# Copying the constant middle columns of the output on ScalarE instead of GpSimd, in a spectral filter fused with two 3x3 convolutions

## The chip, the cores and the metric

One Trainium2 chip; the kernel runs as one program on eight cores, each of which computes two of the sixteen images. The time is the device time of the slowest core in microseconds (us), the median of several runs.

## What is computed

The reference, cut to what matters (x is 16x64x128x128, float32):

```
# layer 0
x_ht = dht_2d(x)                                  # Hartley transform of each 128x128 image
out_ht[:, :, :20, :20] = compl_mul2d(x_ht[:, :, :20, :20], w1)      # 64 -> 64 channels
y = gaussian_smoothing_4d(dht_2d(out_ht) / (H * W))                 # batch, channel, row, column
y = y * (abs(fftfreq(W)) <= 0.25)                 # zeroes the image columns 33 to 95
# layer 1
o = prelu(bn1(conv3x3(bn0(y), w1)))
out = prelu(bn2(conv3x3(o, w2)) + y)
```

The mask zeroes a stretch of image columns in every row. Two convolutions reach two columns into that stretch, so in the output the columns from 36 to 93 of one row all have one value, and it depends on the channel and on the row alone, not on the image.

## The kernel before

A first stage reads the image data and its neighbours, transforms them and mixes the 64 channels (until about 180 us); it is untouched here. The second stage computes the two convolutions of each of the core's two images. Its 18 steps are numbered n = 0 to 17 here: n = 9b + g for image b and group g, B = 2 images of G = 9 groups, each group being four pairs of image columns. All engines run the same order of steps, each with its own queue, tied by semaphores:

- TensorE, step n: six matmuls of the second convolution, which need step n-1's evacuation; six more, which need `v_lo` of n+1 (and `v_lo_repeated` where g % 3 is 2), then `m12_full`; the lifting of the rows of group n+4 (L1172), the transposes of n+5 (L1148); then the other twelve matmuls (L1186) and the residual (L1211), which end with `conv_full`. In the second image groups n+4 and n+5 exist only up to n = 13 and n = 12.
- ScalarE, `step`: evacuates the middle products into `m12` (L628, needs `m12_full` of n and `pq_ready` of n-1), makes the negative part of n+4 (`neg_lift`, L598) and evacuates the transposed rows of n+5 (`zt_evac`, L589), writes three of the four pieces of step n-1 into `obuf` (`columns`, L604, needs VectorE's maximum `y3_ready`), at n = 10 and 13 repeats a piece of `v_lo` (L611), and rounds `v_f` of n+3 to `v_hi` (L617, at every third step also L619).
- VectorE: `lo` of n+2 (L859, `v_lo` = `v_f` - `v_hi`), `prelu1` of n+4 (L844), the fourth obuf piece of n-1 (L913), `sum2` (L877, needs `pq_ready` and `conv_full`), `pair_sums` (L852), and `final_sum` (L887, the maximum, into `y3`). From step n = 14 on its pieces and ScalarE's are two and two (`EVEN_FROM`). At n = 16 it copies two wrapped pieces (L977, L978), at n = 17 its sum and maximum are halved (L898, L906).
- GpSimd: `sums_and_differences` of n (L393 and L394, `pq` from `m12`), a `fill`, `transform` of n+4 (L383, L385, `v_f` from `act_f`), and at n = 9 and 12 a rest of the residual's rows (`yt_rest`, L305).

`obuf` holds both images' output. A `fill` copies the value of column 35 (MID0 - 1) of image 0 into columns 36 to 93 (MID0 to MID1 - 1) for a quarter of the rows of all 128 partitions (FILL = 4): 16 x 58 = 928 elements per partition. There are eight, one at each of the steps 9 to 16: four for image 0, then four for image 1, whose source is image 0's column 35 too. The first waits until ScalarE and VectorE have both written all columns of image 0. SyncE starts two stores of 512 KB for each filled quarter of image 0 (`mid_ready`). For image 1 the eight stores, four on SyncE and four on ScalarE's queue, start when all its fills (`last_mid_ready`) and all its columns are done.

Of the kernel before, what the change touches and what calls it, by code (L numbers as in the profile page):

```python
# [5 lines left out]
ACT = mybir.ActivationFunctionType  # L6
# [6 lines left out]
CORES, IMAGES, C, N, K = 8, 16, 64, 128, 20  # L13
# [62 lines left out]
G = 9  # L76
# [3 lines left out]
MID0, MID1 = 36, 94  # L80


LA = 4
# [22 lines left out]
FILL = 4  # L106

SCATTERED_BY_ACT, SCATTERED_BY_DVE = ((0, 0), (0, 1), (1, 0)), ((1, 1),)
SCATTERED_LAST_BY_ACT, SCATTERED_LAST_BY_DVE = ((0, 0), (0, 1)), ((1, 0), (1, 1))
EVEN_FROM = B * G - 4  # L110

# [10 lines left out]
def conv_seq_kernel(nc, x, wmix, wconv, pcol, prow, fwd, f2tab, cblur, ytab, lift, rowfun, ident, out):  # L124
    with ExitStack() as ctx:
        def sem(name):
            return ctx.enter_context(nc.semaphore(name))

        def sb(name, shape, dt=F32, stack=ctx):
            return stack.enter_context(nc.sbuf_tensor(name, shape, dt))  # L130
# [60 lines left out]
        obuf = sb("obuf", [128, B, C, N])  # L191
# [73 lines left out]
        cols_out = [sem(f"cols_out_{e}") for e in ("act", "dve")]  # L265
        mid_ready = sem("mid_ready")
        v_lo_repeated = sem("v_lo_repeated")
        stored = [sem(f"stored{s}") for s in range(B)]
        last_mid_ready = sem("last_mid_ready")
# [37 lines left out]
        def column_pieces(n, pieces):  # L307

            b, g = n // G, n % G
            e = 4 * g + 1  # L310
            for e0, ne in [(e, 4)] if g != 4 else [(e, 1), (e + 2, 2)]:
                w0 = 2 * e0 + 92 if e0 < EPAD else 2 * (e0 - EPAD - 1)
                q = (e0 - e) * N
                for half, par in pieces:
                    src = y3[par * C:(par + 1) * C, n % 2, q:q + ne * N].rearrange(
                        "p (e h) -> p e h", e=ne)[:, :, half * 64:half * 64 + 64]
                    dst = obuf[half * C:(half + 1) * C, b, :, w0 + par:w0 + par + 2 * ne - 1:2]
                    yield dst.rearrange("p h e -> p e h"), src, SIGN2[par * C:(par + 1) * C]
# [49 lines left out]
        def _(pool):  # L368
# [7 lines left out]
            def transform(j):  # L376


                pool.wait_ge(act_ready, j + 1)
                if j >= AR:  # L380
                    pool.wait_ge(v_lo_ready, j - AR + 1)
                a, v = act_f[:, j % AR], v_f[:, j % AR]
                pool.tensor_tensor(v[:, :, 0:4:3, :], a[:, :, 0:N].rearrange("p e (h s) -> p e s h", s=2),  # L383
                                   a[:, :, 2:2 + N].rearrange("p e (h s) -> p e s h", s=2), ALU.subtract)
                pool.tensor_tensor(v[:, :, 2, :], a[:, :, 2:2 + N:2], a[:, :, 1:1 + N:2],  # L385
                                   ALU.subtract).then_inc(v_ready, 1)

            def sums_and_differences(g):

                pool.wait_ge(m12_out, g + 1)  # L390
                if g > 0:
                    pool.wait_ge(y2_ready, g)
                pool.tensor_tensor(pq[:, :, 0], m12[:, :, 0], m12[:, :, 1], ALU.add)  # L393
                pool.tensor_tensor(pq[:, :, 1], m12[:, :, 0], m12[:, :, 1], ALU.subtract).then_inc(pq_ready, 1)  # L394
# [53 lines left out]
            def yt_rest(t):  # L448

                pool.wait_ge(yt_hi_ready, 3 * (B - 1) + t + 1)  # L450
                pool.wait_ge(v_ready, done)
                yt_second_part(pool, t).then_inc(yt_lo_by_pool, 1)
                pool.wait_ge(yt_lo_by_pool, t)

            def fill(b, part):


                if (b, part) == (0, 0):
                    for written in cols_out:
                        pool.wait_ge(written, G)  # L460
                rows = slice(part * C // FILL, (part + 1) * C // FILL)
                pool.tensor_copy(obuf[:, b, rows, MID0:MID1], obuf[:, 0, rows, MID0 - 1:MID0].to_broadcast(
                    [128, C // FILL, MID1 - MID0])).then_inc(last_mid_ready if b else mid_ready, 1)

            for j in range(LA, B * G + LA):
                sums_and_differences(j - LA)
                if 0 <= j - LA - G < 2 * FILL:
                    fill((j - LA - G) // FILL, (j - LA - G) % FILL)
                if j < B * G:
                    transform(j)  # L470
                done = min(j + 1, B * G)
                if j in POOL_YT_AT:
                    yt_rest(POOL_YT_AT[j])

        @block.scalar
        def _(act):
# [33 lines left out]
            for k in range(KH // 2):  # L510

                act.wait_ge(mix_full, k + 1)
                for p in range(2):
                    rows = slice(p * C, (p + 1) * C)
# [66 lines left out]
            def zt_evac(b, j):  # L581
                act.wait_ge(zt_full, G * b + j + 1)
                if j % G == 4:

                    act.activation(zt[:, 0:192], bank[0:3 * NP, TURN_BANK, 0:192], ACT.Copy)
                    act.activation(zt[:, 192:320], bank[0:3 * NP, TURN_BANK, 192:320], ACT.Copy, scale=0.0)
                    last = act.activation(zt[:, 320:512], bank[0:3 * NP, TURN_BANK, 320:512], ACT.Copy)
                else:
                    last = act.activation(zt[:, :], bank[0:3 * NP, TURN_BANK, :], ACT.Copy)  # L589
                last.then_inc(zt_out, 1)  # L590

            def yt_split(b, t):
                act.wait_ge(yt_out, 3 * b + t + 1)
                act.activation(yt_hi[:, 4 * t:4 * t + 4, :], yt[:, 4 * t:4 * t + 4, :], ACT.Copy).then_inc(yt_hi_ready, 1)

            def neg_lift(b, j):
                act.wait_ge(z1_full, G * b + j + 1)
                act.activation(neg1[:, :], bank[:, Z1_BANK, :], ACT.Relu, scale=-1.0).then_inc(neg1_ready, 1)  # L598

            def columns(n):  # L600

                act.wait_ge(y3_ready, n + 1)
                for dst, src, sign in column_pieces(n, SCATTERED_LAST_BY_ACT if n >= EVEN_FROM else SCATTERED_BY_ACT):
                    last = act.activation(dst, src, ACT.Copy, scale=sign)  # L604
                last.then_inc(cols_out[0], 1)

            def repeat_lo(n):


                act.wait_ge(v_lo_ready, n + 1)  # L610
                act.activation(v_lo[:, VS], v_lo[:, 0].bitcast(F32), ACT.Copy).then_inc(v_lo_repeated, 1)  # L611

            def hi(b, j):
                act.wait_ge(v_ready, G * b + j + 1)
                act.wait_ge(v1_ready, G * b + j + 1)
                at = 4 * (j % 3)
                last = act.activation(v_hi[:, at:at + 4], v_f[:, (G * b + j) % AR], ACT.Copy)  # L617
                if j % 3 == 0:
                    last = act.activation(v_hi[:, VS], v_f[:, (G * b + j) % AR, 0], ACT.Copy)  # L619
                last.then_inc(v_hi_ready, 1)  # L620

            def step(b, g, more):
                if g >= 0:
                    act.wait_ge(m12_full, G * b + g + 1)
                    if G * b + g > 0:

                        act.wait_ge(pq_ready, G * b + g)
                    act.activation(m12[:, :, :, :], bank[:, B_BANK, :].rearrange("p (e s h) -> p e s h", e=4, s=2),  # L628
                                   ACT.Copy).then_inc(m12_out, 1)
                if g + LA < more:  # L630
                    neg_lift(b, g + LA)
                if g + LA + 1 < more:
                    zt_evac(b, g + LA + 1)
                if G * b + g > 0 and g >= 0:
                    columns(G * b + g - 1)
                if g > 0 and (g + 2) % 3 == 0 and g + 2 < more:
                    repeat_lo(G * b + g + 2)
                if 0 <= g + HI < more:
                    if g >= 0:

                        act.wait_ge(conv_full, G * b + g + 1)
                        if G * b + g == 0:
                            act.wait_ge(kept, 1)
                    hi(b, g + HI)
                if g == 0:
                    yt_split(b, TURN_Y_AT[0])
                elif g in TURN_Y_AT and more > G:
                    yt_split(b + 1, TURN_Y_AT[g])
# [11 lines left out]
            for g in range(-LA, 0):  # L660
                z_evac(0, CONV1_FIRST[g])
                step(0, g, 2 * G)
                if g in (-2, -1):
                    yt_split(0, g + 2)
# [19 lines left out]
        def _(dve):  # L684
# [223 lines left out]
            def columns(b, g):  # L908

                n = G * b + g  # L910
                dve.wait_ge(y3_ready, n + 1 + (n == B * G - 1))
                for dst, src, sign in column_pieces(n, SCATTERED_LAST_BY_DVE if n >= EVEN_FROM else SCATTERED_BY_DVE):
                    last = dve.tensor_scalar(dst, src, sign, None, ALU.mult)  # L913
# [473 lines left out]
```

## Time and profile before

| | us |
|---|---|
| median of 3 runs | 339.15 (338.45 to 362.14) |
| profiled execution, its own time | 339.44 |
| its span on the slowest core (core 2) | 337.9 |
| spans of the other cores | 335.6 to 337.8 |

Busy shares over the span: TensorE 86%, VectorE 72%, ScalarE 63%, GpSimd 33%. The span starts at the first and ends at the last instruction of a core; times in the rows are us from its start. A timeline row gives start, duration, engine, line and operation; "idle before" is the time for which the engine had nothing to run, and what ended it. Durations of neighbouring instructions on one engine overlap by about a tenth of a microsecond, so what an instruction costs its queue is the distance between two starts.

### The profile page before, as it was taken

The numbers are of one execution on the slowest core, as the hardware profiler recorded it, in microseconds if no ns is written. First come the engines' busy times: TensorE is split into PE (matmuls) and PEld (weight loads), VectorE is DVE, ScalarE is ACT, GpSimd is POOL, SyncE is SP. The second block draws the span as 40 slices with busy tenths as digits, with TensorE's granted clock in tenths as the row PEclk, the third lists the DMA queues.
The fourth block names the chain that finished last, engine by engine and source line by source line (L and its number), as shares of the span: only waits on it lengthen the run. The fifth ranks groups of instructions, "written<-read, shape, count | busy, mean of one in ns | idle before, by whom it ended". The sixth has DMA issues, their size and how long they took to land.

```text
span 337.9 us, 6931 instructions; the slowest of 8 cores (335.6 to 337.9 us)
## 1 busy us (share of the span) xinstructions
PE 292.0 (86%) x2328; PEld 279.6 (83%) x2328; DVE 243.2 (72%) x355; ACT 211.8 (63%) x316; POOL 112.9 (33%) x124
## 2 busy tenths in 40 slices
PE   0799889989999989999999999999999999959400
PEld 0799889989998989899998899999999998949300
DVE  0588778878888979656565358997787888979900
ACT  2666667667677767211025568899998998766500
POOL 8000000000000000032586048465564479998400
PEclk9999999999999999999999999999999999997955
DMA  7999999999999999996000000000000036740087
GB/s 172 328 339 331 331 336 339 327 327 338 335 326 342 336 327 316 334 327 226 10 2 2 1 0 2 2 0 4 2 0 0 3 63 170 172 98 2 1 239 258
DMA packets 13546, 59.70 MB, mean 177 GB/s; under 512 B 1740, under 2 KB 2504, under 8 KB 12488
## 3 DMA queue, kind: packets, MB, share of 16 engines
q1 hardware_dynamic: 13192, 57.16, 52.5%
q10 hardware_dynamic: 320, 2.10, 1.9%
q8 instruction: 20, 0.33, 0.4%
q14 instruction: 14, 0.11, 0.1%
HBM read 50.87 MB, written 8.39 MB: 175 GB/s over the span
## 4 chain that ended last, share of the span: by engine, by line
PE 42%; DMA 27%; DVE 8%; POOL 7%; issue 6%; ACT 4%; SPq 2%; DVEq 0%; POOLq 0%; ACTq 0%
DMA ring<-in_x_dram 27%; PE bank L1186 8%; PE bank L1054 7%; PE bank L1136 6%; PE bank L1017 5%; PE bank L1172 3%; PE bank L1102 3%; PE bank L1037 3%; DVE x_lo L747 3%; PE bank L1023 2%; PE bank L1211 2%; ACT x_hi L493 2%; POOL v_f L385 2%; SPq L337 2%; DVE obuf L913 2%
## 5 line engine op out<-in xcount | busy, mean ns | idle before, releaser
L747 DVE TENSOR_TENSOR x_lo<-ring,x_hi 128x1280 fp32r<-128x1280 f32 (+1 forms) x65 | 95.0, 1468 | 19.8 <-ACT x_hi L493 18.8
L493 ACT ACTIVATE x_hi<-ring 128x1280 fp32r<-128x1280 f32 (+1 forms) x65 | 81.8, 1259 | 41.1 <-DMA ring<-in_x_dram 40.6
L1017 PE MATMUL bank<-x_hi,fwd_split 128*80 128x256 f32 x640 | 86.1, 285 | 16.5 <-ACT x_hi L493 16.1
L1017 PEld LDWEIGHTS bank<-x_hi,fwd_split 128*80 128x80 f32 x640 | 77.2, 151 | 21.1 <-issue 20.7
L299 POOL TENSOR_TENSOR xx<-hbuf 64x40 f32<-64x40 f32 (+1 forms) x8 | 2.7, 338 | 141.7 <-ACT hbuf L504 138.8
L1186 PE MATMUL bank<-v_hi,w_hi 128*128 128x256 f32 x144 | 43.0, 299 | 6.2 <-DVE v_lo L859 2.9
L604 ACT ACTIVATE obuf<-y,coef 64x256 f32<-64x256 f32 (+2 forms) x56 | 39.1, 698 | 8.9 <-DVE y L887 7.4
L1023 PE MATMUL bank<-x_lo,fwd_split 128*80 128x256 f32 x320 | 44.2, 284 | 0.0
L1186 PE MATMUL bank<-v_hi,w_lo 128*128 128x256 f32 x144 | 40.8, 284 | 0.0
L1186 PE MATMUL bank<-v_lo,w_hi 128*128 128x256 f32 x144 | 40.8, 284 | 0.0
L1023 PEld LDWEIGHTS bank<-x_lo,fwd_split 128*80 128x80 f32 x320 | 37.3, 148 | 0.0
L1186 PEld LDWEIGHTS bank<-v_hi,w_hi 128*128 128x128 f32 x144 | 27.8, 193 | 7.6 <-issue 7.3
L383 POOL TENSOR_TENSOR v_f<-act_f 128x512 f32<-128x512 f32 x18 | 22.3, 1240 | 21.6 <-DVE act_f L844 21.6
L393 POOL TENSOR_TENSOR pq<-m 128x256 f32<-128x256 f32 x18 | 20.4, 1132 | 26.1 <-ACT m L628 23.9
L1186 PEld LDWEIGHTS bank<-v_lo,w_hi 128*128 128x128 f32 x144 | 27.9, 193 | 0.3
L1186 PEld LDWEIGHTS bank<-v_hi,w_lo 128*128 128x128 f32 x144 | 27.7, 192 | 0.0
L859 DVE TENSOR_TENSOR v_lo<-v_f,v_hi 128x1024 fp32r<-128x1024 f32 x18 | 25.4, 1413 | 1.4 <-ACT v_hi L617 0.9
L844 DVE SCALAR_TENSOR_TENSOR act_f<-neg,coef,bank 128x512 f32<-128x512 f32 x18 | 13.4, 744 | 13.8 <-ACT neg L598 13.8
L1054 PE MATMUL bank<-xx,ring 128*128 128x112 f32 x200 | 22.5, 275 | 0.0
L1054 PEld LDWEIGHTS bank<-xx,ring 128*128 128x128 f32 x200 | 22.4, 192 | 0.0
L737 DVE COPY tbuf<-bank 128x160 f32<-128x160 f32 x32 | 14.4, 450 | 8.8 <-PE bank L997 8.8
L617 ACT ACTIVATE v_hi<-v_f 128x1024 fp32r<-128x1024 f32 x18 | 19.0, 1056 | 2.2 <-PE bank L1211 1.6
(133 smaller groups left out, 506.2 us busy)
## 6 DMA issues: line engine op xcount, KB each, us to landing
ring<-in_x_dram SPq DMA_DIRECT2D x63, 640.0 KB, 16.8
ring<-in_wmix_dram SPq DMA_DIRECT2D x10, 640.0 KB, 19.9
out_dram<-obuf SPq DMA_DIRECT2D x12, 512.0 KB, 5.8
out_dram<-obuf ACTq DMA_DIRECT2D x4, 512.0 KB, 11.0
w_f<-in_wconv_dram SPq DMA_DIRECT2D x1, 768.0 KB
f_sb<-in_f2tab_dram SPq DMA_DIRECT2D x1, 487.0 KB, 19.0
ring<-in_x_dram SPq DMA_DIRECT2D x1, 384.0 KB, 16.5
prow_sb<-in_prow_dram SPq DMA_DIRECT2D x1, 320.0 KB, 17.5
```

What stands on the lines that cost most here:

```text
L383: pool.tensor_tensor(v[:, :, 0:4:3, :], a[:, :, 0:N].rearrange("p e (h s) -> p e s h", s=2), a[:, :, 2:2 + N].rearrange("p e (h s) -> p e ...
L393: pool.tensor_tensor(pq[:, :, 0], m12[:, :, 0], m12[:, :, 1], ALU.add)
L493: act.activation(x_hi[:, n % 2, part], ring[:, n % XR, part], ACT.Copy).then_inc(x_hi_ready, 1)
L604: last = act.activation(dst, src, ACT.Copy, scale=sign)
L617: last = act.activation(v_hi[:, at:at + 4], v_f[:, (G * b + j) % AR], ACT.Copy)
L747: dve.tensor_tensor(x_lo[:, n % 2, part], ring[:, n % XR, part], x_hi[:, n % 2, part].bitcast(F32), ALU.subtract).then_inc(x_lo_ready, 1)
L859: last = dve.tensor_tensor(v_lo[:, at:at + 4], v_f[:, n % AR], v_hi[:, at:at + 4].bitcast(F32), ALU.subtract)
L1017: pe.matmul(full, fwd_split[:, t, i * NF:i * NF + BF], x_hi[:, n % 2, i * XW:(i + 1) * XW], start=i + t == 0, stop=False)
L1023: last = pe.matmul(full, fwd_split[:, 0, i * NF:i * NF + BF], x_lo[:, n % 2, i * XW:(i + 1) * XW], start=False, stop=i == BI - 1)
L1054: last = pe.matmul(flat[:, at:at + MIX_WIDE], ring[:, n % XR, m * 128:(m + 1) * 128], xx[cut][:, x_at:x_at + MIX_WIDE], start=True, stop=True)
L1136: last = pe.matmul(bank[:, z_bank(b, n), 0:12 * NP], w[:, 2 * kh + t, :], v[:, 12 * k + t:12 * k + t + 12, :], start=m == 0, stop=m == len ...
L1186: last = pe.matmul(halves[m], w[:, 2 * m + t, :], v[:, at:at + 4, m, :], start=t == 0 and k == 0 and m == ms[0], stop=t == 1 and k == 2 an ...
```

## The change

The function `fill` moves from GpSimd's program to ScalarE's, with the same operands. `pool.tensor_copy` becomes `act.activation(..., ACT.Copy)`. GpSimd's loop over the steps has no fill any more. ScalarE's `step` runs the fills that the new table `FILL_AT` names for step n, after `zt_evac` and ahead of `columns(n - 1)`. The four fills of image 0 stand at steps 10 to 13 (before: 9 to 12). Those of image 1 stand two at step 14, one at 15 and one at 16 (before: one each at 13 to 16). The waits and semaphores are the same, on the new engine.

```diff
+FILL_AT = {10: ((0, 0),), 11: ((0, 1),), 12: ((0, 2),), 13: ((0, 3),), 14: ((1, 0), (1, 1)), 15: ((1, 2),), 16: ((1, 3),)}
@@ gpsimd
-            def fill(b, part):
-                if (b, part) == (0, 0):
-                    for written in cols_out:
-                        pool.wait_ge(written, G)
-                rows = slice(part * C // FILL, (part + 1) * C // FILL)
-                pool.tensor_copy(obuf[:, b, rows, MID0:MID1], obuf[:, 0, rows, MID0 - 1:MID0].to_broadcast(
-                    [128, C // FILL, MID1 - MID0])).then_inc(last_mid_ready if b else mid_ready, 1)
             for j in range(LA, B * G + LA):
                 sums_and_differences(j - LA)
-                if 0 <= j - LA - G < 2 * FILL:
-                    fill((j - LA - G) // FILL, (j - LA - G) % FILL)
@@ scalar
+            def fill(b, part):
+                if (b, part) == (0, 0):
+                    for written in cols_out:
+                        act.wait_ge(written, G)
+                rows = slice(part * C // FILL, (part + 1) * C // FILL)
+                act.activation(obuf[:, b, rows, MID0:MID1], obuf[:, 0, rows, MID0 - 1:MID0].to_broadcast(
+                    [128, C // FILL, MID1 - MID0]), ACT.Copy).then_inc(last_mid_ready if b else mid_ready, 1)
@@ step of scalar
                 if g + LA + 1 < more:
                     zt_evac(b, g + LA + 1)
+                for image, part in FILL_AT.get(G * b + g, ()):
+                    fill(image, part)
                 if G * b + g > 0 and g >= 0:
                     columns(G * b + g - 1)
```

## Rows read from the trace of the kernel before

**Rows 1.** Windows: stretch, its length, busy us per engine, granted TensorE clock, DMA
```profile
core 2: us, PE busy (x) PEld busy (x) DVE busy (x) ACT busy (x) POOL busy (x), PEclk, DMA share, GB/s
...
282.00:287.60 5.60, 5.60 (x49) 5.60 (x49) 5.54 (x7) 4.97 (x8) 5.60 (x6) 1.00 0.75 177
...
300.00:306.50 6.50, 4.37 (x28) 4.19 (x27) 6.16 (x7) 4.29 (x8) 6.45 (x6) 0.82 0.00 0
...
321.00:338.00 17.00, 0.00 (x0) 0.00 (x0) 0.00 (x0) 0.01 (x1) 0.00 (x0) 0.51 0.79 247
```

**Rows 2.** Timeline of ScalarE, steps 11 to 13 (parts)
```profile
282.01 0.60 ACT L628 ACTIVATE m<-bank 128x512 f32<-128x512 f32 x1 [0.29 <-PE bank L1186]
...
284.26 2.33 ACT L604 ACTIVATE obuf<-y,coef 64x256 f32<-64x256 f32 x3 [0.32 <-DVE y L887]
...
289.94 2.30 ACT L604 ACTIVATE obuf<-y,coef 64x256 f32<-64x256 f32 x3 [0.80 <-DVE y L887]
292.26 1.06 ACT L617 ACTIVATE v_hi<-v_f 128x1024 fp32r<-128x1024 f32 x1
...
293.53 0.58 ACT L628 ACTIVATE m<-bank 128x512 f32<-128x512 f32 x1
...
295.59 2.24 ACT L604 ACTIVATE obuf<-y,coef 64x256 f32<-64x256 f32 x3 [0.99 <-DVE y L887]
```

**Rows 3.** Timeline of ScalarE, step 14 and the start of step 15
```profile
299.97 0.60 ACT L628 ACTIVATE m<-bank 128x512 f32<-128x512 f32 x1 [0.75 <-POOL pq L394]
302.70 2.86 ACT L604 ACTIVATE obuf<-y,coef 64x64 f32<-64x64 f32 x6 [2.13 <-DVE y L887]
305.59 1.06 ACT L617 ACTIVATE v_hi<-v_f 128x1024 fp32r<-128x1024 f32 x1
306.55 0.58 ACT L628 ACTIVATE m<-bank 128x512 f32<-128x512 f32 x1
```

**Rows 4.** Timeline of VectorE, steps 11 to 17 (parts)
```profile
289.77 1.63 DVE L859 TENSOR_TENSOR v_lo<-v_f,v_hi 128x1024 fp32r<-128x1024 f32 x1
...
307.28 1.22 DVE L859 TENSOR_TENSOR v_lo<-v_f,v_hi 128x1024 fp32r<-128x1024 f32 x1
...
313.33 1.51 DVE L913 TENSOR_SCALAR obuf<-y,coef 64x256 f32<-64x256 f32 x2
...
319.96 0.89 DVE L913 TENSOR_SCALAR obuf<-y,coef 64x256 f32<-64x256 f32 x2
```

**Rows 5.** Timeline of GpSimd, steps 12 to 17 (parts)
```profile
290.28 1.71 POOL L393 TENSOR_TENSOR pq<-m 128x256 f32<-128x256 f32 x1
...
292.63 1.12 POOL L462 COPY obuf<-obuf 128x928 f32<-128x928 f32 x1
...
313.10 1.02 POOL L462 COPY obuf<-obuf 128x928 f32<-128x928 f32 x1
315.71 0.74 POOL L393 TENSOR_TENSOR pq<-m 128x256 f32<-128x256 f32 x1 [1.59 <-DVE y L877]
```

**Rows 6.** Timeline of TensorE, second convolution at steps 14 and 15 (parts)
```profile
298.42 0.35 PE L1186 MATMUL bank<-v_hi,w_hi 128*128 128x256 f32 x1 [2.18 <-ACT v_lo L611]
...
301.54 0.28 PE L1186 MATMUL bank<-v_hi,w_lo 128*128 128x256 f32 x1
301.65 0.28 PE L1186 MATMUL bank<-v_hi,w_hi 128*128 128x256 f32 x1
...
304.31 0.55 PE L1186 MATMUL bank<-v_hi,w_hi 128*128 128x256 f32 x1 [2.13 <-DVE v_lo L859]
...
305.08 0.41 PE L1186 MATMUL bank<-v_hi,w_hi 128*128 128x256 f32 x1
305.30 0.41 PE L1186 MATMUL bank<-v_lo,w_hi 128*128 128x256 f32 x1
```

**Rows 7.** Instructions on obuf: duration ns min/median/max, first and last start
```profile
L604 ACT ACTIVATE obuf<-y,coef x56: 400/755/847, 218.4 to 320.3; 64x256 f32<-64x256 f32 x44, 64x64 f32<-64x64 f32 x6, 64x128 f32<-64x128 f32 x6
L462 POOL COPY obuf<-obuf x8: 963/1062/1141, 274.2 to 313.1; 128x928 f32<-128x928 f32 x8
```

## The prediction

> **What bounds the kernel now.** The page of the profile names the slowest core and where it is busy; the fills start at 274.2 us of a span of 337.9 [rows 7], so everything before that is untouched, and only the stretch up to the last obuf piece matters. Behind it the stores of image 1 run for 17 us at 247 GB/s with every compute engine idle [rows 1]; they end as many microseconds after the last piece as before, so a microsecond won or lost ahead of 321 is a microsecond of the span.
>
> I next read the table of stretches. From 282.0 to 287.6 VectorE is busy 5.54 of 5.60 us and GpSimd 5.60 of 5.60, ScalarE 4.97 [rows 1]. From 300 to 306.5 it is the same picture: 6.16, 6.45 and 4.29 of 6.50. So VectorE and GpSimd pace the second image, and ScalarE has room. The timelines of the three engines then show what the two are busy with. VectorE's `v_lo` (L859) takes 1.22 us when GpSimd has nothing to run and 1.63 in the middle steps; GpSimd's L393 takes 0.74 alone and 1.71 beside that `v_lo` [rows 4, 5]. The two stretch each other, so their full busy bars are partly waiting. ScalarE's timeline shows its room as idle time ahead of the obuf pieces and of one evacuation: 0.32, 0.80 and 0.99 us at steps 11, 12 and 13 [rows 2], 0.75 ahead of step 14's evacuation, which waits for GpSimd's `pq`, and 2.13 inside step 14 [rows 3]. That is 4.99 us up to step 15.
>
> **What is removed.** GpSimd loses eight copies of 0.96 to 1.14 us, median 1.06 [rows 7]. Until step 14 GpSimd and VectorE then stop being the pace: of a period of about 5.6 us [rows 1] GpSimd keeps some 4.5. `pq` and the maximum of each step come earlier, and the waits of ScalarE listed above go away. That alone ends nothing earlier, since ScalarE gets the same work.
>
> **What is added.** ScalarE had no fill. I bound its cost to the queue, f, by two rows. L617 is 1024 elements and costs 306.55 - 305.59 = 0.96 us from start to start [rows 3]; at step 12 L617 and the 256-element L619 together cost 293.53 - 292.26 = 1.27, so 256 elements cost 0.31 [rows 2]. The slope is 0.65/768 = 0.85 ns per element, and 928 elements give 0.96 - 96 x 0.00085 = 0.88 us. From below nothing beats the proportional share, 0.96 x 928/1024 = 0.87. From above stands the scattered obuf piece, 2.30 us for three of 256 elements [rows 2], 0.77 each, or 2.8 us for 928. The fill writes runs of 58 neighbouring elements and re-reads one element per run; L617 writes neighbours, the obuf piece jumps 128 elements at each. It is nearest to L617, so f = 0.88. The new function is a copy, as in the lines beside it, so no other price of a new operation is added.
>
> **The ScalarE walk to step 15.** Six fills stand at steps 10 to 14 (one, one, one, one, two): 6 x 0.88 = 5.28 us. What they can fill is 4.99 us of idle time, and each of the five idle stretches also cost the 0.10 us by which unhindered neighbours overlap (305.59 + 1.06 - 306.55) [rows 3]: 5.49. Step 10 has no room, so there the fill pushes everything behind it by 0.88: the repeated `v_lo` piece, `v_hi`, the evacuation at 11. VectorE and TensorE wait for them but are not the pace any more. At the evacuations of 12 and 13 the lateness is about 1.3 us (0.88 + 0.88 - 0.42; the same + 0.88 - 0.90).
>
> Step 14 has one more delay. TensorE's second six matmuls of step 14 wait for the repeated `v_lo` piece (2.18 us before) [rows 6], which ScalarE now writes later, and the evacuation waits for them. ScalarE runs one `v_hi` meanwhile. The same order stands at step 11, and there ScalarE waited 0.29 for TensorE [rows 2]; with the overlap that is 0.39 us. So the evacuation of 15 comes 5.28 + 0.39 - 5.49 = 0.18 us late, if TensorE runs at full clock.
>
> It may not. TensorE will have idled over 3 us ahead of these matmuls: its first six need the evacuation of 13, which is over at 293.53 + 1.3 + 0.6 = 295.4, and take until about 296.1; the repeated piece, ready near 298.4 before, comes 1.3 + 0.88 - 1.09 = 1.1 us later, near 299.5 [rows 2, 6]. Before, after a wait of 2.13 us ahead of 304.31, its matmuls were 0.21 us apart (305.08 to 305.30) where they had been 0.11 apart (301.54 to 301.65) [rows 6]; the granted clock of that stretch is 0.82 on average [rows 1]. Six matmuls at the lower level, 1.2 instead of 2.4 GHz, cost 6 x 0.10 = 0.6 us. The Trainium skill, TensorE: Matmul & The Clock Gate, Part 1, says that the throttled state is the default and activity releases it; by it a longer idle stretch makes the lower level likelier, and the rows here agree with the direction.
>
> I take the lower clock: evacuation 15 at 306.55 + 0.18 + 0.6 = 307.3, `v_hi` ready just then. VectorE's `v_lo` of 17 started at 307.28, although `v_hi` was ready at 305.59 + 1.06 = 306.65, because VectorE was late with steps 13 and 14 [rows 3, 4]. Those are now early, so it starts at 307.3: gain 0. At full clock it would start at 306.75: gain 0.5. I put 0.1 into the sum.
>
> **The tail, steps 15 to 17.** Here VectorE sets the end. The last fill on GpSimd, 313.10 to 314.12, lies over VectorE's two obuf pieces at 313.33, which took 1.51 us; the same two pieces took 0.89 undisturbed at 319.96 [rows 4, 5]. That is 0.6 us on the path: the sum of step 16 follows the pieces, GpSimd's last L393 waits 1.59 for that sum [rows 5], and the last maximum and pieces wait for `pq`. The other two fills there (before steps 15's and 16's `pq`) lie under waits and give nothing. ScalarE's fills at 15 and 16 lie in front of waits: from the evacuation at 306.55 on it works 0.5 on that, 1.5 on two pieces and 0.5 on each further evacuation, and the maximum of 15, after which VectorE still had two wrapped copies ahead of its pieces at 313.33, is not there before about 311.5 [rows 3, 4]; at step 16 the fill ends near 311. Without this cover each would cost 0.88 on ScalarE.
>
> For this term the Trainium skill, SBUF — State Buffer, Who interferes with whom, gives another size: a GpSimd operation that starts first holds the port pair it shares with VectorE for the whole instruction, and ScalarE never waits. By it the whole 1.02 us of the fill could be VectorE's, and the result 338.1; the row has 0.6.
>
> **SyncE.** The stores of image 0's quarters start up to 3 us later (the last fill of that image ended at 293.75 [rows 5], now near 296.6). All DMA is quiet from 300 to 306.5 [rows 1]: even 3 us later they end ahead of the next stores at 321. If this cover were gone, 3 us is what it would cost.
>
> **Sum.** -0.1 (walk) - 0.6 (tail) = -0.7 us: the profiled execution's 339.44 becomes 338.7. It stands 0.3 above the median of the runs, 339.15, so the forecast for the median is 338.5.
>
> **The rivals.**
>
> - ScalarE becomes the bound (slower). Every 0.1 us on f costs 0.6 us at step 15, since six fills lie in a row without slack. The gain of 0.7 is eaten at f = 0.88 + 0.12 = 1.00 us. For it: the reading of one element 58 times and a jump per run have no row of their own, and GpSimd's copy of this size takes 0.96 at best. Against: L617's rate. At f = 1.2, 6 x 0.32 = 1.9 later: 340.4.
> - The fill runs at the rate of the scattered pieces, 2.8 us: 6 x 1.9 = 11.5 later, 350. Only this passes 2%.
> - More is won: full clock (0.5 more) and the whole last fill of 1.02 us off VectorE's path instead of 0.6 (0.4 more): 337.6. For it: a wait of 2.18 us left the matmuls 0.11 apart [rows 6], and VectorE's two wrapped copies stand just under that fill. Against: the fall after 2.13 us, and that GpSimd's other work keeps the port busy in the fill's place.
> - Nothing changes: the port is taken in the tail by L393 and L394 in place of the fill, which then start earlier, and the walk ends as late as before: 339.1.
>
> **Chances.** Forecast 0.45 (338.0 to 338.9), ScalarE the bound 0.25, more won 0.14, nothing 0.13, scattered rate 0.03. Signs are mixed, so the likeliest case has its own range of 338.0 to 338.9. The range for 8 in 10 reaches from 337.1 (more won, less half a microsecond for the spread of the median: two of the three runs shown lie 0.7 apart) to 340.6 (f about 1.2). A measurement of this kernel can tell about 2% from no change, 6.8 us: slower by that is the scattered rate alone, 0.03; no case reaches 2% faster, and 0.01 is kept for it; within is 0.96.
>
> **What the profile will show.** The fill on ScalarE: start to next start 0.88 us. ScalarE between 278 and 306 without idle time ahead of L604 and with a wait for TensorE at step 14 alone. VectorE's waits move to ScalarE's results. L859 in the middle steps below 1.63, GpSimd idle by about 1 us a step. The evacuation of step 15 near 307, TensorE's clock low around 300 to 303, the two pieces of VectorE at step 16 at 0.9. The prediction is wrong if a fill takes over 1.0, if the evacuation of step 15 is over 1 us away from 307, or if the last piece ends outside 319 to 322.

## The result, and the profile after

| | before | changed |
|---|---|---|
| median of 22 runs each | 339.94 us | 338.59 us |
| ratio, 95% interval | | 0.9967 (0.9951 to 0.9983) |
| span of the profiled execution, slowest core | 337.9 (core 2) | 337.1 (core 0) |

The changed kernel is faster by 0.33%, 1.1 us (0.6 to 1.7): within 2%, but clear of zero. In the 22 runs the kernel before has a median of 339.94, 0.8 above the one that the prediction started from, so its 338.5 is to be compared with care: the forecast was a change of -0.7, the measured one is -1.1. The ratio is not the quotient of the two medians (0.9960); it leaves out the one run of the kernel before that took 362.14 us, in the chip's slower state.

For the causes I use a distance that the first stage and its DMA do not touch: from the start of ScalarE's evacuation of step 9 to the end of its last obuf piece. On the slowest core before it goes from 269.67 to 321.01, 51.34 us; on the slowest core after, from 269.55 (first row below) to 318.69 + 1.46 = 320.15, 50.60. From the timelines of all eight cores, in us after the evacuation of step 9 (means of eight cores):

| evacuation of step | 11 | 12 | 13 | 14 | 15 | 16 | 17 | last piece ends |
|---|---|---|---|---|---|---|---|---|
| before | 12.34 | 17.90 | 23.84 | 30.30 | 36.90 | 40.38 | 45.34 | 51.26 |
| changed | 13.17 | 19.15 | 25.05 | 31.09 | 37.16 | 40.07 | 44.51 | 50.24 |

The changed kernel is late by 0.8, 1.25, 1.2, 0.8 and 0.3 us from step 11 to 15, and early only from step 16 on. It ends 1.02 us earlier. These distances come from one profiled execution of each kernel.

The timeline of ScalarE in the changed kernel, to set beside [rows 2, 3] (slowest core, core 0; L605 is the fill, L595 the obuf pieces, L629 the evacuation, L618 the `v_hi`, L612 the repeated `v_lo`):

```profile
269.55 0.59 ACT L629 ACTIVATE m<-bank 128x512 f32<-128x512 f32 x1
...
284.53 0.99 ACT L605 ACTIVATE obuf<-obuf 128x928 f32<-128x928 f32 x1
285.40 2.32 ACT L595 ACTIVATE obuf<-y,coef 64x256 f32<-64x256 f32 x3
287.75 1.06 ACT L618 ACTIVATE v_hi<-v_f 128x1024 fp32r<-128x1024 f32 x1
...
301.01 0.60 ACT L629 ACTIVATE m<-bank 128x512 f32<-128x512 f32 x1 [0.97 <-PE bank L1189]
301.51 1.83 ACT L605 ACTIVATE obuf<-obuf 128x928 f32<-128x928 f32 x2
303.24 2.82 ACT L595 ACTIVATE obuf<-y,coef 64x64 f32<-64x64 f32 x6
306.09 1.06 ACT L618 ACTIVATE v_hi<-v_f 128x1024 fp32r<-128x1024 f32 x1
307.06 0.58 ACT L629 ACTIVATE m<-bank 128x512 f32<-128x512 f32 x1
...
318.69 1.46 ACT L595 ACTIVATE obuf<-y,coef 64x256 f32<-64x256 f32 x2 [1.28 <-DVE y L909]
```

A fill costs its queue 285.40 - 284.53 = 0.87 us, and up to step 15 the pieces behind it have no wait any more. Between 278 and 306 us ScalarE now idles only 0.29 and 0.24 us for TensorE at step 11, as before, and 0.97 at step 14; it has become the pace. The waits of VectorE and GpSimd show the same from the other side (waits from 274 to 322 us: who waited for whom, us in total, number of waits, longest):

```profile
POOL pq L396 <- ACT m L629: 17.1, 7, 4.6
...
DVE y L880 <- PE bank L1214: 4.8, 4, 3.0
DVE v_lo L862 <- ACT v_hi L618: 3.1, 4, 1.2
```

The windows of the changed kernel (same columns as [rows 1]; core 0):

```profile
282.00:287.60 5.60, 5.60 (x49) 5.60 (x49) 3.78 (x6) 5.04 (x8) 3.21 (x4) 1.00 0.66 162
...
293.50:300.00 6.50, 3.54 (x25) 3.20 (x25) 5.15 (x7) 6.45 (x10) 5.23 (x5) 0.87 0.88 203
300.00:306.50 6.50, 6.50 (x37) 6.50 (x36) 3.05 (x5) 5.45 (x11) 1.42 (x2) 0.61 0.28 81
...
321.00:338.00 17.00, 0.00 (x0) 0.00 (x0) 0.00 (x0) 0.00 (x0) 0.00 (x0) 0.50 0.79 247
```

VectorE fell from 5.54 to 3.78 us busy and GpSimd from 5.60 to 3.21 in the first of them, and the time did not follow. In the third VectorE is busy 3.05 of 6.50. TensorE's clock is at 0.61 there. The stores at the end are as before, 17 us at 247 GB/s.

VectorE's tail in the changed kernel (to set beside [rows 4]; L880 is the sum, L980 and L981 the wrapped copies, L916 its pieces):

```profile
307.26 1.23 DVE L862 TENSOR_TENSOR v_lo<-v_f,v_hi 128x1024 fp32r<-128x1024 f32 x1 [0.59 <-ACT v_hi L618]
...
310.12 0.69 DVE L880 TENSOR_TENSOR y<-pq,bank 128x512 f32<-128x512 f32 x1
...
312.90 0.28 DVE L981 CAST v_hi<-v_hi 128x256 fp32r<-128x256 f32 x1
313.22 0.92 DVE L916 TENSOR_SCALAR obuf<-y,coef 64x256 f32<-64x256 f32 x2
```

The `v_lo` of 17 starts at 307.26, where it was at 307.28 [rows 4], and the pieces of step 16 take 0.92 us instead of 1.51.

### The profile page after: what moved, and what is told of

It reads as the page before. It is cut to its first block, busy times and chain, and to the rows that moved or that the text cites. A ratio compares the mean times of both kernels' runs of the same rounds, so it can differ in the third digit from the quotient of the medians.

```text
span 337.1 us, 6931 instructions; the slowest of 8 cores (334.4 to 337.1 us)
## 1 busy us (share of the span) xinstructions
PE 292.8 (87%) x2328; PEld 280.7 (83%) x2328; DVE 236.5 (70%) x355; ACT 218.1 (65%) x324; POOL 99.0 (29%) x116
## 4 chain that ended last, share of the span: by engine, by line
PE 41%; DMA 30%; ACT 10%; DVE 6%; issue 4%; SPq 2%; POOL 1%; ACTq 0%; DVEq 0%; POOLq 0%
DMA ring<-in_x_dram 30%; PE bank L1189 9%; PE bank L1057 7%; PE bank L1139 7%; PE bank L1175 4%; ACT obuf L595 3%; PE bank L1105 3%; PE bank L1040 3%; DVE x_lo L750 3%; ACT x_hi L484 2%; PE bank L1020 2%; PE bank L1214 2%; PE bank L1151 2%; SPq L340 2%; ACT obuf L605 1%
## 5 line engine op out<-in xcount | busy, mean ns | idle before, releaser
L595 ACT ACTIVATE obuf<-y,coef 64x256 f32<-64x256 f32 (+2 forms) x56 | 38.9, 695 | 3.3 <-DVE y L890 1.6
L396 POOL TENSOR_TENSOR pq<-m 128x256 f32<-128x256 f32 x18 | 17.1, 951 | 40.5 <-ACT m L629 39.4
L386 POOL TENSOR_TENSOR v_f<-act_f 128x512 f32<-128x512 f32 x18 | 21.3, 1182 | 24.5 <-DVE act_f L847 24.3
L862 DVE TENSOR_TENSOR v_lo<-v_f,v_hi 128x1024 fp32r<-128x1024 f32 x18 | 23.5, 1307 | 5.5 <-ACT v_hi L618 4.1
L618 ACT ACTIVATE v_hi<-v_f 128x1024 fp32r<-128x1024 f32 x18 | 19.0, 1056 | 2.2 <-PE bank L1214 1.6
```

The costliest lines, as they stand in the source:

```text
L862: last = dve.tensor_tensor(v_lo[:, at:at + 4], v_f[:, n % AR], v_hi[:, at:at + 4].bitcast(F32), ALU.subtract)
```

## The experiments

Theory: the fill that leaves VectorE's path in the tail brings the gain, and the walk of ScalarE to step 15 nets about nothing, since six fills lie in a row without slack. Rivals: the relief of GpSimd in the middle brings it, or ScalarE's fills lie in idle time and cost nothing. Twelve runs, each timed against the kernel before. The table gives the ratio to it with its interval, and the distances of above. Ratio and distance can differ by about a microsecond, since the ratio takes in the first stage and the slowest core alone: run 3 is 5.1 us ahead in distance and 3.9 (2.9 to 4.9) in time.

| run | ratio (95%) | evac. 14 | evac. 15 | last piece |
|---|---|---|---|---|
| before | 1 | 30.30 | 36.90 | 51.26 |
| changed | 0.9967 (0.9951 to 0.9983) | 31.09 | 37.16 | 50.24 |
| 1, last fill alone on ScalarE | 0.9990 (0.9972 to 1.0009) | 30.32 | 36.95 | 50.72 |
| 2, all but the last | 1.0005 (0.9988 to 1.0022) | 31.31 | 37.38 | 51.25 |
| 3, fills of one column | 0.9885 (0.9856 to 0.9915) | 28.12 | 32.96 | 46.14 |
| 4, one fill more at step 12 | 1.0004 (0.9985 to 1.0022) | 32.07 | 38.14 | 51.24 |
| 5, matmuls in TensorE's wait | 0.9955 (0.9934 to 0.9976) | 30.87 | 36.94 | 50.03 |
| 6, step 14's fills on GpSimd | 0.9929 (0.9897 to 0.9962) | 31.32 | 36.48 | 49.57 |
| 7, 5 and 6 together | 0.9919 (0.9891 to 0.9946) | 30.89 | 35.28 | 48.47 |
| 8, image 1 by DMA | 0.9928 (0.9902 to 0.9953) | 30.90 | 35.61 | 48.73 |
| 9, image 0 behind the transform | 0.9905 (0.9883 to 0.9928) | 27.69 | 33.80 | 47.34 |
| 10, 7 and 9 together | 0.9906 (0.9884 to 0.9927) | 29.27 | 33.62 | 48.15 |
| 11, 9, DMA, matmuls | 0.9900 (0.9863 to 0.9936) | 29.27 | 33.62 | 47.64 |
| 12, 11 without the matmuls | 0.9909 (0.9882 to 0.9937) | 27.69 | 33.37 | 47.59 |

**1. The last fill alone.** (`POOL_FILL_AT` names fills at the old place in GpSimd's order.)

```diff
-FILL_AT = {10: ((0, 0),), 11: ((0, 1),), 12: ((0, 2),), 13: ((0, 3),), 14: ((1, 0), (1, 1)), 15: ((1, 2),), 16: ((1, 3),)}
+FILL_AT = {16: ((1, 3),)}
+POOL_FILL_AT = {9: ((0, 0),), 10: ((0, 1),), 11: ((0, 2),), 12: ((0, 3),), 13: ((1, 0),), 14: ((1, 1),), 15: ((1, 2),)}
```

> The kernel before, but with the last of its eight fills (step 16) on ScalarE; the other seven stay on GpSimd. Theory (the gain is the last fill leaving VectorE's path in the tail): 0.6 to 0.8 us faster than before, a ratio near 0.998; VectorE's wrapped copies and pieces of step 16 (L977/L978 and L913 of before) take 0.3 and 0.9 us, everything up to step 15 as before. Rival (the gain comes from the middle steps, where GpSimd is relieved): no change from before.

The ratio leaves it open, -0.1% with an interval that holds zero. The traces do not: up to step 15 it is the kernel before, and the last piece ends 0.54 us earlier in the mean. Seven cores stand at 50.45 to 50.59, that is 0.7 early; on the eighth, at 52.12, VectorE's instructions fell under GpSimd's in another order from step 13 on, and why is open. VectorE's tail of this run on core 0:

```profile
312.56 0.28 DVE L995 CAST v_hi<-v_hi 128x256 fp32r<-128x256 f32 x1
312.87 0.92 DVE L930 TENSOR_SCALAR obuf<-y,coef 64x256 f32<-64x256 f32 x2
```

**2. All but the last.**

```diff
-FILL_AT = {10: ((0, 0),), 11: ((0, 1),), 12: ((0, 2),), 13: ((0, 3),), 14: ((1, 0), (1, 1)), 15: ((1, 2),), 16: ((1, 3),)}
+FILL_AT = {10: ((0, 0),), 11: ((0, 1),), 12: ((0, 2),), 13: ((0, 3),), 14: ((1, 0), (1, 1)), 15: ((1, 2),)}
+POOL_FILL_AT = {16: ((1, 3),)}
```

> The changed kernel, but with the last fill (step 16) back on GpSimd; seven fills on ScalarE. Theory (the walk of ScalarE through steps 10 to 14 nets about nothing): within 0.4 us of before, ratio 0.999 to 1.001, the evacuation of step 15 near 307. Rival (the middle brings the gain): a ratio of 0.997 as for the whole change.

The gain is gone: 51.25 against 51.26. That is 1.01 us later than the changed kernel, but 0.22 of it stands already at the evacuation of step 14 (31.31 against 31.09), where the two kernels do the same work: TensorE's clock was low early on more cores of this run. Between cores with the same evacuation of 14 the fill costs 0.75 us (30.78: ends at 50.69 against 49.94) and 0.82 (about 31.45: 51.41 against 50.59). The timelines of GpSimd and VectorE on core 0 show how one fill does it:

```profile
312.32 1.02 POOL L465 COPY obuf<-obuf 128x928 f32<-128x928 f32 x1
...
312.44 1.04 DVE L995 CAST v_hi<-v_hi 128x256 fp32r<-128x256 f32 x1
```

The fill begins 0.12 us ahead of VectorE's wrapped copy, which then ends 0.14 us behind the fill; alone that copy takes 0.28. Seven fills moved bring nothing in the mean, and the eighth brings 0.8: the theory stands for the place, and the middle rival falls.

**3. What all fills cost where they stand.** Each fill writes one column of 58; the kernel leaves out the values of the others, which are set to zero.

```diff
-                act.activation(obuf[:, b, rows, MID0:MID1], obuf[:, 0, rows, MID0 - 1:MID0].to_broadcast(
-                    [128, C // FILL, MID1 - MID0]), ACT.Copy).then_inc(last_mid_ready if b else mid_ready, 1)
+                act.activation(obuf[:, b, rows, MID0:MID0 + 1], obuf[:, 0, rows, MID0 - 1:MID0], ACT.Copy).then_inc(last_mid_ready if b else mid_ready, 1)
@@ gpsimd, behind transform(j), in the first image
+                if 0 <= j - LA - 1 < 2 * FILL:
+                    early = j - LA - 1
+                    pool.memset(obuf[:, early // FILL, <rows of early % FILL>, MID0:MID1], 0.0)
```

> The changed kernel with each fill on ScalarE cut to one column (16 elements per partition, 0.2 us or less); the middle columns are set to zero by GpSimd in its idle time in the first image, so the output's middle is left out. It shows what the fills still cost where they stand. Theory (six fills lie in a row without slack on ScalarE): the evacuation of step 15 comes 2 to 4 us earlier than in the changed kernel, ratio to before 0.987 to 0.992. Rival (ScalarE's fills lie in idle time, which was the reason to put them there): as the changed kernel, ratio 0.997.

The evacuation of step 15 comes 37.16 - 32.96 = 4.2 us earlier than in the changed kernel and the end 4.1 us earlier, where six fills are 5.2 us of ScalarE's time and six short ones 0.7. From the evacuation of 15 to the end both kernels take the same, 13.1 to 13.2 us: the fills at steps 15 and 16 cost nothing. The short ones took 0.24 us, 0.12 from start to start:

```profile
283.68 0.24 ACT L608 ACTIVATE obuf<-obuf 128x16 f32<-128x16 f32 x1
283.80 2.31 ACT L598 ACTIVATE obuf<-y,coef 64x256 f32<-64x256 f32 x3
```

So the wait that the fills were put into is no free room: it exists because VectorE is slow, and it closes when GpSimd no longer holds VectorE up. The rival of free fills falls.

**4. One fill more.**

```diff
+                if G * b + g == 12:
+                    act.activation(obuf[:, 1, 0:16, MID0:MID1], obuf[:, 0, 0:16, MID0 - 1:MID0].to_broadcast(
+                        [128, 16, MID1 - MID0]), ACT.Copy)
```

> The changed kernel with one more fill on ScalarE, at step 12. Theory (no slack): the evacuation of step 15 and the end come 0.87 us later than in the changed kernel, ratio to before 0.999 to 1.000. Rival (slack in the steps to 15): no change from the changed kernel, 0.997.

The evacuation of step 13 is 0.87 us later than in the changed kernel (25.92 against 25.05), that of 14 0.98, the end 1.00. What goes beyond 0.87 comes from TensorE's clock, low early on more cores here: the cores that come first at 14 are 0.87 later than their like in the changed kernel (31.65 against 30.78) and end 0.86 later (50.80 against 49.94). Every microsecond on ScalarE before step 15 is one on the end; the gain of the whole change is about as large as one fill.

**5. TensorE's clock.** Twelve matmuls ahead of the second six of step 14, into a bank that nobody reads.

```diff
+                if G * b + g == 14:
+                    for _ in range(12):
+                        pe.matmul(bank[:, SPARE_BANK, 0:512], w_hi[1][:, 0, :], v_hi[:, <four of step 14>, 0:2, :], start=True, stop=True)
```

> The changed kernel with 12 matmuls of 512 columns, whose result nobody reads, in TensorE's wait of step 14 (2.96 us in the changed kernel's profile). Theory (that wait drops the granted clock to its lower level, 0.6 us on the evacuation of step 14 and up to 0.6 us on the end): granted clock 1.0 from 296 to 306 us, evacuation of 14 at 0.6 us earlier, the end 0.3 us earlier in the mean over the cores, ratio to before 0.996. Rival (the clock is hidden by ScalarE's work): the clock is up and the end where it was, 0.997.

The changed kernel's TensorE, and the windows of this run (core 4; same columns as in [rows 1]):

```profile
299.24 0.55 PE L1189 MATMUL bank<-v_hi,w_hi 128*128 128x256 f32 x1 [2.96 <-ACT v_lo L612]
299.59 0.41 PE L1189 MATMUL bank<-v_lo,w_hi 128*128 128x256 f32 x1
299.81 0.41 PE L1189 MATMUL bank<-v_hi,w_lo 128*128 128x256 f32 x1
...
305.20 0.28 PE L1189 MATMUL bank<-v_hi,w_hi 128*128 128x256 f32 x1
305.31 0.28 PE L1189 MATMUL bank<-v_lo,w_hi 128*128 128x256 f32 x1
```
```profile
293.50:300.00 6.50, 6.20 (x39) 5.24 (x39) 5.25 (x7) 6.16 (x11) 4.75 (x5) 1.00 0.85 204
300.00:306.50 6.50, 5.45 (x44) 5.26 (x42) 4.15 (x6) 6.41 (x12) 1.52 (x2) 1.00 0.21 61
```

In the changed kernel the matmuls behind the wait of 2.96 us are 0.22 us apart, then 0.11 from 305.2 on. With the spare matmuls the clock stays at 1.00. The last piece of the changed kernel ends at 50.57 to 50.61 on three cores, at 49.91 to 50.05 on four and at 50.29 on one; here all eight stand between 49.99 and 50.05. So the low clock costs 0.6 us where it falls early, and the mean gains 0.21. The intervals of the two ratios overlap, so this gain is one of the traces alone. At the evacuation of 14 the 0.6 of the theory was too much, since on some cores the clock fell only behind these matmuls: it came 0.22 earlier in the mean. The end, for which 0.3 was expected, came 0.21 earlier.

**6, 7 and 8. Fewer fills ahead of step 15.**

```diff
@@ runs 6 and 7
-FILL_AT = {10: ((0, 0),), 11: ((0, 1),), 12: ((0, 2),), 13: ((0, 3),), 14: ((1, 0), (1, 1)), 15: ((1, 2),), 16: ((1, 3),)}
+FILL_AT = {10: ((0, 0),), 11: ((0, 1),), 12: ((0, 2),), 13: ((0, 3),), 15: ((1, 2),), 16: ((1, 3),)}
+POOL_FILL_AT = {14: ((1, 0), (1, 1))}
@@ run 8 (without its waits), SyncE, behind the two stores of each quarter of image 0
+FILL_AT = {10: ((0, 0),), 11: ((0, 1),), 12: ((0, 2),), 13: ((0, 3),)}
+                sp.dma_start(obuf[:, 1, rows, MID0:MID1], obuf[:, 0, rows, MID0:MID1]).then_inc(last_mid_ready, 16)
```

> The changed kernel with the two fills of step 14 back on GpSimd (behind its differences of step 14, where it then idles 4.6 us); the other six on ScalarE. Theory (six fills in a row set ScalarE's pace, so two fewer pay, but TensorE's low clock takes over at step 14): the end 0.5 to 0.9 us earlier than in the changed kernel, ratio to before 0.995. Rival (any fill on GpSimd costs VectorE as much as it spares ScalarE): no change, 0.997.

> The fills of step 14 on GpSimd and the 12 matmuls in TensorE's wait together. Theory: the two limits of step 14 fall together, the evacuation of step 15 comes some 2 us earlier than in the changed kernel, the end 1.5 to 2.2 us, ratio to before 0.991. Rival (VectorE's order of work sets the end): not more than either alone, 0.995.

> Image 1's four fills as DMA copies of image 0's filled columns inside SBUF (SyncE's queue, behind the stores of the same quarter); image 0's four fills stay on ScalarE. Theory (DMA is idle from 303 to 320 and hides the copies of 232-byte runs): the end 0.5 to 2 us earlier than in the changed kernel, ratio to before 0.991 to 0.995. Rival (8192 short runs hold the queue until the last stores): later than the changed kernel.

In 6 the last piece ends at 49.1 on four cores and at 50.0 to 50.1 on the other four: two fills off ScalarE, and on half of the cores the gain is nearly gone. The cause is the clock, since with the matmuls (7) all eight stand at 48.45 to 48.50, 1.8 us ahead of the changed kernel. The DMA copies (8) do about the same, 1.5 us. Their four issues landed in a median of 7.9 us and did not hold up the stores:

```profile
obuf<-obuf SPq DMA_DIRECT2D x4, 464.0 KB, 7.9
```

**9. Another place on GpSimd.** In the changed kernel's trace GpSimd idles between its transform and the next `pq`. Image 0's fills go there (`POOL_LATE_FILL_AT`, behind `transform`):

```diff
-FILL_AT = {10: ((0, 0),), 11: ((0, 1),), 12: ((0, 2),), 13: ((0, 3),), 14: ((1, 0), (1, 1)), 15: ((1, 2),), 16: ((1, 3),)}
+FILL_AT = {14: ((1, 0), (1, 1)), 15: ((1, 2),), 16: ((1, 3),)}
+POOL_LATE_FILL_AT = {9: ((0, 0),), 10: ((0, 1),), 11: ((0, 2),), 13: ((0, 3),)}
```

> The changed kernel with image 0's four fills back on GpSimd, but behind its transform (at steps 9, 10, 11 and 13), where the changed kernel's trace shows it idle for 1.4 to 3.1 us; image 1's four stay on ScalarE. Theory (it was the place of the fill in GpSimd's order, between the differences and the transform, as much as the engine, that cost VectorE its time): the evacuation of step 13 comes 1.5 to 2.5 us earlier than in the changed kernel, the end 1.5 us or more, ratio to before 0.990. Rival (the port that GpSimd and VectorE share is full once ScalarE is no longer the pace): the steps come at the pace of before, 5.6 us, and the end within 0.5 us of the changed kernel, 0.996.

The evacuation of step 14 comes at 27.69, 2.6 us ahead of the kernel before, which had the same four fills on the same engine (and a fifth at step 13), and 3.4 ahead of the changed kernel. GpSimd's order, and VectorE's `v_lo` beside it, in this run:

```profile
287.53 1.13 POOL L388 TENSOR_TENSOR v_f<-act_f 128x512 f32<-128x512 f32 x1
288.63 0.61 POOL L390 TENSOR_TENSOR v_f<-act_f 128x256 f32<-128x256 f32 x1
289.19 1.16 POOL L465 COPY obuf<-obuf 128x928 f32<-128x928 f32 x1
290.80 1.83 POOL L398 TENSOR_TENSOR pq<-m 128x256 f32<-128x256 f32 x1 [0.45 <-ACT m L643]
...
290.82 1.21 DVE L876 TENSOR_TENSOR v_lo<-v_f,v_hi 128x1024 fp32r<-128x1024 f32 x1
```

The fill is over before the input of the next `pq` is there: GpSimd idles 0.45 us behind it. The three steps from evacuation 11 to 14 take 15.35 us together, where the kernel before took 17.96, and run 3, with next to no fill at all, 15.67. So behind the transform GpSimd does these four fills at no price up to step 14: what they cost before was their place, not the engine. Two things go with that place, and no run parts them. One is the delay of everything behind each fill. The other is the first fill's wait at step 9, in the kernel before (core 2) and in this run (core 6, where the evacuation of 9 is at 272.26):

```profile
274.24 1.06 POOL L462 COPY obuf<-obuf 128x928 f32<-128x928 f32 x1 [2.19 <-ACT obuf L604]
280.02 0.72 POOL L393 TENSOR_TENSOR pq<-m 128x256 f32<-128x256 f32 x1 [0.27 <-POOL yt_lo L305]
...
276.84 1.11 POOL L465 COPY obuf<-obuf 128x928 f32<-128x928 f32 x1
279.89 1.41 POOL L398 TENSOR_TENSOR pq<-m 128x256 f32<-128x256 f32 x1 [0.27 <-POOL yt_lo L310]
```

Ahead of the transform the fill made GpSimd wait 2.19 us for ScalarE's pieces; behind it there was no wait. The `pq` of step 10 starts 10.35 us after the evacuation of 9 before, 7.63 in this run. GpSimd is so 2.7 us late at step 10; against this run it is 1.8 late at step 11 and 3.8 at step 13. As an estimate from these distances, the first fill's wait may be about half of the price, and the order of the later fills the rest.

**10, 11 and 12. The gains do not add.** 10 is 9 with 7; 11 is 9 with 8 and the matmuls, with no fill on ScalarE; 12 is 11 without the matmuls.

> The run with image 0's fills behind GpSimd's transform, plus the two fills of step 14 on GpSimd and the 12 matmuls in TensorE's wait; ScalarE keeps the fills of steps 15 and 16. Theory: the gains add up, the end 1 us or more ahead of the run with step 14's fills and the matmuls alone, ratio to before 0.987. Rival (shared port full): as that run, 0.992.

> Image 0's fills behind GpSimd's transform, image 1's as DMA copies inside SBUF, the 12 matmuls; no fill on ScalarE. Theory: near the run whose fills are cut to one column, ratio to before 0.985 to 0.990. Rival (the copies are done too late or the shared port is full): 0.992.

> As the run with image 0's fills behind GpSimd's transform and image 1's by DMA, without the 12 matmuls: with image 0's fills off ScalarE the wait that they filled is gone (evacuation of step 14 at 27.7 us after that of step 9 without them, 29.3 with them, in the two runs before). Theory: evacuation of 14 at 27.7, of 15 at 32.1, the last piece at 46.1 us after the evacuation of 9, 4 us ahead of the changed kernel and within 0.1 of the run with fills of one column; ratio to before 0.986. Rival (without the matmuls TensorE's clock falls and takes it back): 47.6 or later, ratio 0.990.

The theory that the gains add up fails. With image 0's fills gone from ScalarE, TensorE's wait of step 14 is gone too, and the 12 matmuls stand in the path: 29.27 against 27.69 in run 9. Without them (12) step 14 is at 27.69 again, but the last piece ends at 47.59, where 46.1 was expected. The windows of run 12 (core 0) say why:

```profile
293.50:300.00 6.50, 5.59 (x46) 5.42 (x45) 6.43 (x8) 4.88 (x9) 6.24 (x6) 1.00 0.64 151
300.00:306.50 6.50, 4.43 (x35) 4.06 (x33) 6.16 (x6) 5.61 (x10) 4.97 (x5) 1.00 0.74 164
```

The clock is at 1.00, so the rival's cause is not it; VectorE is busy 6.43 and 6.16 of 6.50, and GpSimd 6.24 in the first. They are the pace again, as in the kernel before. My 46.1 had added the stretch of run 11 from step 14 to 15 (4.35 us; here 5.68), which was most likely short there because the matmuls had held up step 14 while VectorE went on. Runs 9 to 12 are one version within their intervals; 9 is the simplest and ends first in the traces. Its interval (0.9883 to 0.9928) lies under that of the changed kernel (0.9951 to 0.9983): against the kernel before it wins 0.95%, 3.2 us.

## Why the prediction was right

- **The cost of a fill on ScalarE.** Predicted 0.88 us, measured 0.87. Reading one element 58 times costs nothing that shows beside the rate of the `v_hi` instruction.
- **The walk.** Lateness at the evacuations of 12 and 13: predicted 1.3 and 1.3, measured 1.25 and 1.21. Evacuation of 15: predicted 307.3, on the slowest core 307.06; as distances, 0.75 late was forecast, 0.6 was measured on that core and 0.26 in the mean. Waits at step 11 to 14 in front of the obuf pieces: gone, as said. Run 4 shows that there is no slack (0.87 for one fill between like cores, as expected), so the rival in which ScalarE is the bound was near: at an f of about 1.05 instead of 0.87 the gain would have been spent. Two signs missed: ScalarE still waits for TensorE at step 11 as well (0.29 and 0.24), and GpSimd idles 2.5 to 3.1 us ahead of `pq` in steps 11 and 12, not about 1.
- **TensorE's clock.** It fell, on the slowest core in the wait of 2.96 us. The `v_lo` of 17 came at 307.26 for 307.3. But it did not cost every core alike: four cores gained 1.2 to 1.4 us, three 0.6 to 0.8. ScalarE's wait ahead of the evacuation of 14 is 0.96 to 0.97 us on these three and 0.29 to 0.41 on the four, which are the forecast's two cases. The term for this step, 0.1 in the sum, was right for the slow three and too small in the mean. Run 5 measures what the low clock still takes, 0.21 us in the mean and 0.6 on those three. That the rows "agree with the direction" of a longer idle stretch was more than they show: a wait of 2.18 us left the matmuls 0.11 apart and the next one, of 2.13, did not [rows 6].
- **The tail.** Predicted 0.6 us from the pieces of step 16. Run 1 gives 0.7 on seven of eight cores, run 2 0.75 to 0.82. This is a term that was sized too low. I had read it on the slowest core alone, where the fill lay over the pieces; on six of the eight cores of the kernel before it lay over the wrapped copy, as on core 0, where the fill starts at 312.66:

```profile
312.79 1.04 DVE L978 CAST v_hi<-v_hi 128x256 fp32r<-128x256 f32 x1
313.86 0.92 DVE L913 TENSOR_SCALAR obuf<-y,coef 64x256 f32<-64x256 f32 x2
```

  That copy takes 0.28 us in the changed kernel, so 0.76 were lost. By the Trainium skill, SBUF — State Buffer, Who interferes with whom, a VectorE instruction in a 2-port mode and a GpSimd instruction exclude each other, and the one that issues first keeps the shared ports for the whole instruction. The copy's end just behind the fill's, here and in run 2, agrees with it. But of the fill's 1.02 us, all of which could be VectorE's by the prediction's reading of that rule, only some 0.8 were.
- **SyncE.** The quarters of image 0 were stored later, DMA still moved 81 GB/s between 300 and 306.5, and nothing waited for it: the stores at the end take 17 us as before.
- **The sum.** Predicted -0.7 us, measured -1.02 in the traces and -1.1 (0.6 to 1.7) in the runs. Two terms were short: the tail, by 0.1 to 0.2, and the four cores on which the clock cost less. On the three slow cores the gain of 0.6 to 0.8 meets the forecast by two errors that cancel, a tail of 0.8 and a walk that comes out about 0.15 late (run 2's five late cores end at 51.38 to 51.44, the kernel before at 51.22 to 51.34), where 0 was forecast for the low clock. That 338.59 lies 0.1 from 338.5 is luck as well: the baseline stood 0.8 higher, and the two medians lie 1.35 apart instead of 0.65. "More is won" was half true: the full-clock part on four cores, and about half of the step from 0.6 to 1.02 in the tail. "Nothing changes" is excluded by the interval.

What the prediction did not see is where the fills belong. It wrote that relief of GpSimd "ends nothing earlier, since ScalarE gets the same work"; that is so, but run 9 shows that half of the work could have stayed on GpSimd at no price up to step 14, a few instructions further on in its order.

## What to carry to other kernels

An idle stretch on an engine is free room only if what ends it is not itself sped up by the move; here the maximum that ScalarE waited for came early as soon as GpSimd was relieved, and each fill then cost its full 0.87 us. Before moving work to another engine, try another place in the order of the same one: behind what others wait for, not in front of it. When an instruction of another engine starts just ahead of one on the critical path and holds it up, moving that one away can be worth more than moving many: here one fill in the tail brought 0.8 us, the seven others nothing.

## What the hardware showed that I had not expected

- A VectorE cast of 128x256 that takes 0.28 us took 1.04 when a GpSimd copy of 1.02 us had begun 0.12 us ahead of it, and ended 0.14 us behind that copy (run 2).
- DMA copies inside SBUF in runs of 232 bytes, 464 KB each, landed in a median of 7.9 us (run 8) and did the work of four fills without holding up the end.
- What 12 spare matmuls are worth depends on what else sets the pace. In TensorE's wait they brought 0.2 us in the mean with the changed kernel (run 5) and 1.1 with two fills fewer on ScalarE (run 7 against 6). Where there is no such wait they put the evacuation of 14 back by 1.6 us (run 11 against 12), though not the end (47.64 against 47.59).
